# The sorted expert stage: 104 of its steps put into engine loops of eight, and four gather buffers in place of eight

## The chip, the cores and the metric

The kernel runs on one core of one Trainium2 chip. Its metric is the device time of one execution in microseconds (us). The core has five engines, each with its own instruction stream: TensorE (PE; its weight loads are listed apart as PEld), VectorE (DVE), ScalarE (ACT), GpSimd (POOL) and SyncE (SP, which here only issues transfers). They wait for one another by semaphores. An engine's sequencer reads its stream: it hands operations to the engine, and itself does the waits, the register arithmetic, the loads of a number into a register and the branches. In the profile those have a "q" behind the engine's name (PEldq, SPq).

## The reference

A decoder of two layers on 64 sequences of 128 tokens with 128 features: self attention, cross attention and experts, twice. The change lies in the experts of the first layer. Cut to what matters:

```
def _L0_ffn_ref(x, Wg, W1, W2, W3):              # E = 8 experts, H = 352, D = 128
    scores = xt @ Wg.T
    topk_scores, topk_idx = jax.lax.top_k(scores, 2)
    gate = jax.nn.silu(jnp.einsum('td,ehd->teh', xt, W1))
    up = jnp.einsum('td,ehd->teh', xt, W2)
    y = jnp.einsum('teh,edh->ted', gate * up, W3)
    w = jnp.einsum('tke,tk->te', onehot, topk_scores)
    out = jnp.einsum('te,ted->td', w, y)
x = x + _L0_ffn_ref(_layernorm(x), ...)
```

Each token goes to its two best experts of eight, and the two results are added with the two scores as weights.

## The kernel before

The kernel is a row of stages. The stage before this one (wide cross attention, `cross_attention_wide`) also picks each token's two experts and writes the token's row into a table in device memory, sorted by expert (`f0_rows_in`). `sparse_experts` (line 1137) then works on blocks of 128 rows of one expert: `ALL` = 2 x 64 + 7 = 135 blocks, in an order that is worked out on the chip. Three lists in on-chip memory say what block b is: `at_row` its first row in the table, `at_up` and `at_down` the offset of its expert in the weights. Sixteen groups of four sequences (`EACH` = 4, `LISTS` = 16) are sorted one after another, so that after `done_by(j)` = 8j + 15 blocks the rows of group j are all done.

One step t of the stage, in each engine's own order, works on several blocks at once (lags `UP` = 2, `TURN` = 3, `DOWN` = 4):

- SyncE (lines 1209 to 1220) loads the row number of block t (`values_load`), waits until the x buffer is free, and loads the block's 128 rows into one of four buffers `xin`; then it loads the row number of block t-5, waits for its result and writes it into a second table (`f0_rows_out`).
- TensorE (lines 1233 to 1262) does the up products of block t-2 (loads the offset at line 1235; three matmuls each for two weight matrices, each split in a high and a low part, lines 1242 to 1244), the down product of block t-4 (offset at line 1246, three matmuls in two passes each, line 1251), the transpose of the rows of block t (line 1257) and three transposes of the activation of block t-3 (line 1262).
- ScalarE takes silu of the up product (line 1277), the high part of the transposed rows (1281) and the transposed activation (1285).
- VectorE multiplies (line 1371), makes the low part of the rows (1375) and copies the result out of the accumulator (1380). At every second step it combines one sequence: `combine` (line 1319) adds the two gathered results with their weights (line 1322) and takes the statistics of the sum (1324).
- GpSimd (lines 1289 to 1308) waits for each group until its blocks are written, gathers the two results of each sequence with indirect transfers (line 1304) into one of `RING` = 8 buffers `yg`, and works out the scalars of the norm for a group that is combined.

All of this is written out: the Python loop over t runs when the program is made, so every step has instructions of its own, with constants for the wait values, the buffer addresses and the places in the lists. The offsets that come out of the lists are in registers already. GpSimd's loop is written out too, and is not touched. Three other stages (`run_slots`, line 52) use engine loops: `Fori` at line 60 repeats a body of four or eight steps, with a register i in place of the constants. Their loop code shows under line 60, their waits under line 70 (`wait`, the helper which leaves out a wait for nothing) and under their own lines.

Of the kernel before, what the change touches and what calls it, by code (L numbers as in the profile page):

```python
# [22 lines left out]
P = 128  # L23
# [1113 lines left out]
def sparse_experts(c):  # L1137
# [6 lines left out]
    EACH = 4  # L1144
    LISTS = B // EACH
    ALL = 2 * B + E - 1
    RING = 8
    HALF = 12582912.0
    ctx, sb, ps, sem = stage_scope(c)
    with ctx:  # L1150
# [26 lines left out]

        names = ("raw_in", "w3_in", "plan_in", "split_hi", "split_lo", "late", "own",
                 "value_ready", "list_ps", "listed", "xT_ps", "hi_ready", "lo_ready", "g_ps", "u_ps", "sg_ready", "act_ready",
                 "aT_ps", "aT_ready", "y_ps", "y_ready", "padded", "added")  # L1180
        (raw_in, w3_in, plan_in, split_hi, split_lo, late, own,
         value_ready, list_ps, listed, xT_ps, hi_ready, lo_ready, g_ps, u_ps, sg_ready, act_ready,
         aT_ps, aT_ready, y_ps, y_ready, padded, added) = (sem(n) for n in names)
        gathered = [sem(f"gathered{n}") for n in range(RING)]
        got_in = [sem(f"got_in{n}") for n in range(4)]
        sent = [sem(f"sent{n}") for n in range(4)]
# [8 lines left out]

            return min(2 * EACH * (j + 1) + E - 1, ALL)

        def combine_at(t):

            return [EACH * j + r for j in range(LISTS) for r in range(EACH) if done_by(j) + 8 + 2 * r == t]  # L1200

        @block.sync
        def _(sp):
            sp.dma_start(plan[:, :], c.inp["late_f0_plan"]).then_inc(plan_in, 16)
            sp.dma_start(raw[1][:, :], c.inp["late_f0_2"]).then_inc(raw_in, 16)
            sp.dma_start(w3[:, :], c.inp["late_f0_3"].rearrange("p e k d -> p (e k d)")).then_inc(w3_in, 16)
            sp.wait_ge(listed, 1)
            sp.wait_ge(late, 2 * 16 * EACH)
            for b in range(ALL + DOWN + 1):
                if b < ALL:  # L1210
                    row = nc.values_load(at_row[0:1, b:b + 1], engines=[sp.engine], min_val=0, max_val=last_row,
                                         skip_runtime_bounds_check_because="a block's number is below that of the regions' blocks")
                    wait(sp, xT_ps, b - 3)
                    sp.dma_start(xin[:, b % 4, :], xr[bass.ds(row, P), :]).then_inc(got_in[b % 4], 16)
                o = b - DOWN - 1
                if o >= 0:
                    row = nc.values_load(at_row[0:1, o:o + 1], engines=[sp.engine], min_val=0, max_val=last_row,
                                         skip_runtime_bounds_check_because="a block's number is below that of the regions' blocks")
                    sp.wait_ge(y_ready, o + 1)
                    sp.dma_start(yr[bass.ds(row, P), :], yo[:, o % 4, :]).then_inc(sent[o % 4], 16)  # L1220

        @block.tensor
        def _(pe):
# [6 lines left out]
            pe.wait_ge(listed, 1)  # L1230
            pe.wait_ge(split_lo, 2)
            pe.wait_ge(w3_in, 16)
            for t in range(ALL + DOWN):
                if 0 <= (b := t - UP) < ALL:
                    up = nc.values_load(at_up[0:1, b:b + 1], engines=[pe.engine], min_val=0, max_val=(E - 1) * H,
                                        skip_runtime_bounds_check_because="the expert's number is 0 to 7 before it is scaled")
                    pe.wait_ge(hi_ready, b + 1)
                    pe.wait_ge(lo_ready, b + 1)
                    for w, bank, taken, ready in ((0, ps_g, sg_ready, g_ps), (1, ps_u, act_ready, u_ps)):
                        wait(pe, taken, b - 1)  # L1240
                        out = bank[b % 2][:, 0:H]
                        nc.tensor.matmul(out, x_hi[:, b % 2, :], w_hi[w][:, bass.ds(up, H)], start=True, stop=False)
                        nc.tensor.matmul(out, x_hi[:, b % 2, :], w_lo[w][:, bass.ds(up, H)], start=False, stop=False)
                        nc.tensor.matmul(out, x_lo[:, b % 2, :], w_hi[w][:, bass.ds(up, H)], start=False, stop=True).then_inc(ready, 1)
                if 0 <= (b := t - DOWN) < ALL:
                    down = nc.values_load(at_down[0:1, b:b + 1], engines=[pe.engine], min_val=0, max_val=(E - 1) * 3 * D,
                                          skip_runtime_bounds_check_because="the expert's number is 0 to 7 before it is scaled")
                    pe.wait_ge(aT_ready, b + 1)
                    wait(pe, y_ready, b)
                    for j in range(3):  # L1250
                        ins = nc.tensor.matmul(ps_y[:, 0:D], aT[:, b % 2, j * P:j * P + P], w3[:, bass.ds(down + j * D, D)],
                                               start=j == 0, stop=j == 2)
# [5 lines left out]
                if 0 <= (b := t - TURN) < ALL:  # L1258
                    pe.wait_ge(act_ready, b + 1)
                    wait(pe, aT_ready, b)  # L1260
                    for j in range(3):
                        ins = nc.tensor.transpose(ps_t[:, j * P:j * P + P], act_in[:, b % 2, j * P:j * P + P], c.ident[:, :])
                    ins.then_inc(aT_ps, 1)

        @block.scalar
        def _(act):
            for n in range(2):
                if n == 1:
                    act.wait_ge(raw_in, 16)
                nc.scalar.activation(w_hi[n][:, :], raw[n][:, :], ACT.Copy).then_inc(split_hi, 1)  # L1270
            act.wait_ge(padded, 1)
            nc.scalar.activation(warm[:, :], act_in[:, 0, H:H + 1], ACT.Silu)
            for t in range(ALL + DOWN):
                if 0 <= (b := t - UP) < ALL:
                    act.wait_ge(g_ps, b + 1)
                    wait(act, act_ready, b - 1)
                    nc.scalar.activation(sg[:, b % 2, :], ps_g[b % 2][:, 0:H], ACT.Silu).then_inc(sg_ready, 1)
                if t < ALL:
                    act.wait_ge(xT_ps, t + 1)
                    wait(act, u_ps, t - 1)  # L1280
                    nc.scalar.activation(x_hi[:, t % 2, :], ps_x[t % 2][:, 0:P], ACT.Copy).then_inc(hi_ready, 1)
                if 0 <= (b := t - TURN) < ALL:
                    act.wait_ge(aT_ps, b + 1)
                    wait(act, y_ps, b - 1)
                    nc.scalar.activation(aT[:, b % 2, :], ps_t[:, 0:3 * P], ACT.Copy).then_inc(aT_ready, 1)

        @block.gpsimd
        def _(pool):
# [21 lines left out]
        def _(dve):  # L1310
# [54 lines left out]
            done = 0  # L1365
            for t in range(ALL + DOWN):
                if 0 <= (b := t - UP) < ALL:
# [3 lines left out]
                    nc.vector.tensor_tensor(act_in[:, b % 2, 0:H], sg[:, b % 2, :], ps_u[b % 2][:, 0:H], ALU.mult).then_inc(act_ready, 1)  # L1371
                if t < ALL:
                    dve.wait_ge(hi_ready, t + 1)
                    wait(dve, u_ps, t - 1)
                    nc.vector.tensor_tensor(x_lo[:, t % 2, :], ps_x[t % 2][:, 0:P], x_hi[:, t % 2, :].bitcast(F32),
                                            ALU.subtract).then_inc(lo_ready, 1)
                if 0 <= (b := t - DOWN) < ALL:
                    dve.wait_ge(y_ps, b + 1)
                    wait(dve, sent[b % 4], 16 * (b // 4))
                    nc.vector.tensor_copy(yo[:, b % 4, :], ps_y[:, 0:D]).then_inc(y_ready, 1)  # L1380
                for i in combine_at(t):
                    combine(i)
                    done += 1
            for i in range(done, B):
                combine(i)


def attention_over_heads(c):
# [1277 lines left out]
```

## Time and profile before

| | |
|---|---|
| median of 3 runs | 3332.81 us (3332.43 to 3334.53) |
| profiled execution, its own time | 3332.43 us |
| its span, first to last instruction | 3330.6 us |
| mean granted TensorE clock | 0.953 |
| TensorE, VectorE, ScalarE, GpSimd busy | 87%, 68%, 60%, 54% of the span |
| instruction transfers, queue 8 and queue 14 | 174 and 104 |

The span is what one profiled execution took from its first to its last instruction. The page gives averages over all stages; a stage is read from the view of windows, which cuts the span in stretches, and a single line from the view of its instructions, which gives how many there are, their shortest, median and longest duration in ns, and when the first and the last of them started. The sequencers' instructions are in that view alone. The list stage runs its 135 steps from about 1425 to 1742 us.

### The profile page before, as it was taken

The page shows a single profiled execution, that of the slowest core. Times are in us where ns is not written, and L with a number is a line of the kernel's source. Part 1 is how long each engine was busy: PE and PEld are TensorE (multiplying, and loading weights), DVE is VectorE, ACT ScalarE, POOL GpSimd, SP SyncE. Part 2 cuts the span into 40 slices and gives each one's busy share as a digit, 9 for nine tenths or more (in the row PEclk, how much of TensorE's full clock was granted, in tenths as well). Part 3 has the DMA queues.
Part 4 walks back from the last instruction along what each step waited for, and adds up shares of the span by engine and source line. Part 5 has one row for each costly group of instructions (what it writes and reads, how often), then busy time and mean ns, then how long its engine had stood idle before and what let it go on. Part 6 is the DMA issues. An engine that isn't in the chain of part 4 may idle for free. (4 is left out here: it accounts for less than half of the span.)

```text
span 3330.6 us, 76283 instructions
## 1 busy us (share of the span) xinstructions
PE 2888.1 (87%) x25090; PEld 2399.3 (72%) x25090; DVE 2267.0 (68%) x4922; ACT 1999.2 (60%) x4290; POOL 1788.4 (54%) x3184
## 2 busy tenths in 40 slices
PE   5999999799999999589986999974788888888886
PEld 4666666588888888489875777763577777777774
DVE  4777777467766766456656999976767677676542
ACT  3556555476666666345544666654767776776662
POOL 2232231346666666626667777734656656666552
PEclk9999999899999999899998999985999999999998
DMA  4444444100000000123321000000000000000000
GB/s 137 127 134 134 134 131 125 59 2 9 13 13 13 13 13 14 54 73 84 89 78 35 0 0 0 0 1 0 1 4 4 5 8 4 4 8 5 7 5 10
DMA packets 205098, 129.07 MB, mean 39 GB/s; under 512 B 14254, under 2 KB 197524, under 8 KB 204180
## 3 DMA queue, kind: packets, MB, share of 16 engines
q1 hardware_dynamic: 196628, 108.57, 11.5%
q0 software_dynamic: 8192, 16.79, 1.7%
q8 instruction: 174, 2.85, 0.4%
q14 instruction: 104, 0.85, 0.1%
HBM read 34.82 MB, written 90.51 MB: 38 GB/s over the span
## 5 line engine op out<-in xcount | busy, mean ns | idle before, releaser
L2138 POOL TENSOR_TENSOR x_sq<-x_e 128x1232 f32<-128x1232 f32 x64 | 143.3, 2240 | 265.6 <-DVE x_t_sq L2293 261.8
L1508 POOL TENSOR_TENSOR a_qk<-a_qkv 128x2048 f32<-128x2048 f32 x64 | 235.2, 3676 | 58.0 <-ACT a_qkv L1483 55.1
L1441 PE MATMUL a_ps_s<-a_qk,w_ident 128*128 128x256 f32 x1024 | 236.3, 384 | 24.0 <-POOL a_qk L1508 23.9
L960 POOL TENSOR_TENSOR x_p<-x_p,x_rz 128x1232 f32<-128x1232 f32 x64 | 143.9, 2248 | 169.4 <-DVE x_rz L1069 169.4
L1441 PEld LDWEIGHTS a_ps_s<-a_qk,w_ident 128*128 128x128 f32 x1024 | 191.8, 192 | 53.3 <-issue 21.3
L1490 ACT ACTIVATE a_r<-a_o,w_a_rows 128x128 f32<-128x128 f32 x512 | 220.8, 523 | 2.1 <-DVE a_o L1540 2.1
L199 POOL TENSOR_TENSOR a_four<-stats 128x4 f32<-128x4 f32 (+1 forms) x47 | 9.6, 204 | 384.1 <-DVE stats L529 270.0
L1304 POOL DMA_INDIRECT f_yg<-f_rows_out,f_index x128 | 124.0, 969 | 136.8 <-issue 71.2
L512 DVE TENSOR_REDUCE a_nmax<-a_ps_s 128x4 f32<-128x512 f32 x256 | 159.0, 684 | 40.9 <-PE a_ps_s L317 40.9
L2027 ACT ACTIVATE x_pT<-x_ps_s 77x512 f32<-77x512 f32 x256 | 142.2, 588 | 72.2 <-PE x_ps_s L1909 72.0
L1076 DVE TENSOR_REDUCE x_top<-x_ps_s 128x16 f32<-128x1232 f32 x64 | 91.3, 1426 | 114.3 <-PE x_ps_s L700 114.1
L837 ACT ACTIVATE x_uu_hi<-x_ps_u 128x308 fp32r<-128x308 f32 x256 | 101.9, 423 | 110.9 <-PE x_ps_u L700 110.8
L421 ACT ACTIVATE a_e<-a_ps_s 128x512 f32<-128x512 f32 x256 | 152.5, 600 | 24.0 <-PE a_ps_s L333 24.0
L1459 PEld LDWEIGHTS a_ps_y<-w_a_o,a_r 128*128 128x128 f32 x1024 | 123.5, 196 | 57.4 <-issue 39.8
L2133 POOL TENSOR_TENSOR x_d<-x_d,x_g 128x1232 f32<-128x1232 f32 x64 | 143.8, 2248 | 28.6 <-ACT x_g L2092 28.6
L1459 PE MATMUL a_ps_y<-w_a_o,a_r 128*128 128x128 f32 x1024 | 131.9, 283 | 25.9 <-DVE x L1555 24.7
L1909 PE MATMUL x_ps_s<-w_ident,x_d 128*77 128x128 f32 x1024 | 146.6, 282 | 6.1 <-DVE x_d L2286 6.0
L1530 DVE TENSOR_TENSOR a_ev<-a_ps_e,a_qkv 128x2048 f32<-128x2048 f32 x64 | 146.0, 2281 | 5.3 <-ACT a_ps_e L1497 3.0
L1909 PEld LDWEIGHTS x_ps_s<-w_ident,x_d 128*77 128x77 f32 x1024 | 126.9, 154 | 29.2 <-issue 19.2
L1536 DVE TENSOR_REDUCE a_ps_e<-a_ev 128x128 f32<-128x2048 f32 x64 | 143.1, 2236 | 0.0
L991 POOL DMA_INDIRECT f_rows_in<-f_xr,f_where x120 | 121.0, 1008 | 39.6 <-issue 28.6
L1007 DVE TENSOR_TENSOR x_uu_lo<-x_ps_u,x_uu_hi 128x308 fp32r<-128x308 f32 x256 | 110.8, 472 | 43.8 <-ACT x_uu_hi L837 43.3
(552 smaller groups left out, 9822.1 us busy)
## 6 DMA issues: line engine op xcount, KB each, us to landing
f_rows_in<-a_zeros SPq DMA_DIRECT2D x31, 1088.0 KB, 5.4
f_rows_out<-a_zeros SPq DMA_DIRECT2D x31, 1088.0 KB, 8.8
f_xin<-f_rows_in SPq DMA_DIRECT2D x135, 64.0 KB
f_rows_out<-f_yo SPq DMA_DIRECT2D x135, 64.0 KB
out<-x SPq DMA_DIRECT2D x16, 256.0 KB, 2.3
f_raw<-in_late_f SPq DMA_DIRECT2D x2, 1408.0 KB, 5.7
w_ctx<-in_ctx SPq DMA_DIRECT2D x1, 2464.0 KB
f_rows_in<-f_xr,f_where POOLq DMA_INDIRECT x128, 2.3
```

The lines of the kernel that those rows point to most:

```text
L421: nc.scalar.activation(e[:, u % 2, GROUP * g:GROUP * g + GROUP, :], ps_s[g][:, :].rearrange("p (t q) -> p t q", t=GROUP), ACT.Exp, scale=s ...
L512: nc.vector.tensor_reduce(nmax[:, GROUP * g:GROUP * g + GROUP], ps_s[g][:, :].rearrange("p (t k) -> p t k", t=GROUP), AX.X, ALU.max, negat ...
L960: nc.gpsimd.tensor_tensor(wide, wide, rz[:, :].unsqueeze(2).broadcast_to([P, HEADS, K]), ALU.mult).then_inc(p_ready, 1)
L1441: ins = nc.tensor.matmul(ps_s[u % 2][:, 0:HEADS * HEADS], c.ident[:, :], qk[:, u % 2, k, :, :], start=k == 0, stop=k == HD - 1)
L1459: ins = nc.tensor.matmul(ps_y[:, 0:D], r[:, u % 2, k, :, :], c.w["a1_o"][:, k, :], start=k == 0, stop=k == HD - 1)
L1490: ins = nc.scalar.activation(r[:, u % 2, :, :, a], o[:, u % 2, :, :].rearrange("p h d -> p d h"), ACT.Copy, scale=c.w["a1_rows"][:, a:a + 1])
L1508: nc.gpsimd.tensor_tensor(qk[:, u % 2, :, :, :], qkv[:, u, 0, :, :].unsqueeze(3).broadcast_to(full), qkv[:, u, 1, :, :].unsqueeze(2).broad ...
L1530: nc.vector.tensor_tensor(ev[:, :, :, :], weights_of(u).unsqueeze(2).broadcast_to(n), qkv[:, u, 2, :, :].unsqueeze(1).broadcast_to(n), ALU ...
L1536: nc.vector.tensor_reduce(sums_of(u), ev[:, :, :, :], AX.X, ALU.add).then_inc(sums_done, 1)
L1909: ins = nc.tensor.transpose(ps_s[0:K, r, j * P:j * P + P], d[:, spread % RING, r, j, :], c.ident[:, :])
L2133: nc.gpsimd.tensor_tensor(wide, wide, g[:, a, b, :].unsqueeze(2).broadcast_to([P, HEADS, K]), ALU.mult).then_inc(dg_ready, 1)
L2138: nc.gpsimd.tensor_tensor(sq[:, :, :], e[:, s % 2, :, :], e[:, s % 2, :, :], ALU.mult).then_inc(sq_ready, 1)
```

## The change

`sparse_experts` alone changes. Steps 0 to 23 and 128 to 150 stay written out; steps 24 to 127 become 13 turns of a loop of eight steps, on SyncE, TensorE, ScalarE and VectorE, each with its own loop register. `slot(t, k, i)` is one step: t is a number, or i x 8 + k within a loop; k picks the buffers. Wait values, places in the lists, and on VectorE the sequence that is combined, its weights and its statistics, come from i. The order of the instructions within a step is the same; the combinations stand at the same steps, except that the last six, which followed the steps, now have steps of their own (up to 150) with nothing else in them. The semaphore of `combine` is now one of its own (`summed`), counted from the sequence's number. The gather buffers go from eight to four, so GpSimd's wait (line 1302, `wait(pool, added, i - RING + 1)`) is for the combination four sequences back.

```
-    RING = 8
+    RING = EACH
+    TURNS = 2 * EACH
...
-        def combine_at(t):
-
-            return [EACH * j + r for j in range(LISTS) for r in range(EACH) if done_by(j) + 8 + 2 * r == t]
+        BEHIND = done_by(0) + TURNS
+        FIRST = -(-BEHIND // TURNS) * TURNS
+        TURNED = ALL - ALL % TURNS
+        ENDED = done_by(LISTS - 1) + 2 * TURNS
+
+        def run_blocks(eng, slot):
+
+            for t in range(FIRST):
+                slot(t, t, None)
+            with eng.Fori(FIRST // TURNS, TURNED // TURNS) as i:
+                for k in range(TURNS):
+                    slot(i * TURNS + k, k, i)
+            for t in range(TURNED, ENDED):
+                slot(t, t, None)
+
+        def block_of(t, i, lag):
+
+            return t - lag if i is not None or 0 <= t - lag < ALL else None
+
+        def fourth(k, i, lag):
+
+            return (k - lag) // 4 + (0 if i is None else 2 * i)
...
-            for b in range(ALL + DOWN + 1):
-                if b < ALL:
-                    row = nc.values_load(at_row[0:1, b:b + 1], engines=[sp.engine], min_val=0, max_val=last_row,
+            def slot(t, k, i):
+                if (b := block_of(t, i, 0)) is not None:
+                    row = nc.values_load(at_row[0:1, bass.ds(b, 1)], engines=[sp.engine], min_val=0, max_val=last_row,
...
                     wait(sp, xT_ps, b - 3)
-                    sp.dma_start(xin[:, b % 4, :], xr[bass.ds(row, P), :]).then_inc(got_in[b % 4], 16)
+                    sp.dma_start(xin[:, k % 4, :], xr[bass.ds(row, P), :]).then_inc(got_in[k % 4], 16)
...
+            run_blocks(sp, slot)
...
-            for t in range(ALL + DOWN):
-                if 0 <= (b := t - UP) < ALL:
-                    up = nc.values_load(at_up[0:1, b:b + 1], engines=[pe.engine], min_val=0, max_val=(E - 1) * H,
+            def slot(t, k, i):
+                if (b := block_of(t, i, UP)) is not None:
+                    u = (k - UP) % 2
+                    up = nc.values_load(at_up[0:1, bass.ds(b, 1)], engines=[pe.engine], min_val=0, max_val=(E - 1) * H,
...
-                if t < ALL:
-                    pe.wait_ge(got_in[t % 4], 16 * (t // 4 + 1))
-                    wait(pe, lo_ready, t - 1)
-                    nc.tensor.transpose(ps_x[t % 2][:, 0:P], xin[:, t % 4, :], c.ident[:, :]).then_inc(xT_ps, 1)
+                if (b := block_of(t, i, 0)) is not None:
+                    pe.wait_ge(got_in[k % 4], 16 * fourth(k, i, 0) + 16)
+                    wait(pe, lo_ready, b - 1)
+                    nc.tensor.transpose(ps_x[k % 2][:, 0:P], xin[:, k % 4, :], c.ident[:, :]).then_inc(xT_ps, 1)
...
-            def combine(i):
-                dve.wait_ge(gathered[i % RING], 32 * (i // RING + 1))
+            def combine(s, r, j):
+                dve.wait_ge(gathered[r], 32 * j + 32)
                 for n in range(2):
-                    after(nc.vector.scalar_tensor_tensor(out=c.x[:, i, :], in0=yg[:, i % RING, n, :], scalar=c.f0_weight[:, n, i:i + 1],
-                                                         in1=c.x[:, i, :], op0=ALU.mult, op1=ALU.add))
-                nc.vector.bn_stats(c.stats[:, i, :], c.x[:, i, :]).then_inc(added, 1)
+                    nc.vector.scalar_tensor_tensor(out=c.x[:, s, :], in0=yg[:, r, n, :], scalar=c.f0_weight[:, n, bass.ds(s, 1)],
+                                                   in1=c.x[:, s, :], op0=ALU.mult, op1=ALU.add).then_inc(summed, 1)
+                    dve.wait_ge(summed, 2 * s + n + 1)
+                nc.vector.bn_stats(c.stats[:, s, :], c.x[:, s, :]).then_inc(added, 1)
...
+                j, r = divmod(k - BEHIND, TURNS)
+                if r % 2 == 0 and (i is not None or 0 <= j < LISTS):
+                    j = j if i is None else i + j
+                    combine(j * EACH + r // 2, r // 2, j)
```

## Rows read from the trace of the kernel before

**Rows 1.** The page, busy us and share of the span, by engine.

```profile
PE 2888.1 (87%) x25090; PEld 2399.3 (72%) x25090; DVE 2267.0 (68%) x4922; ACT 1999.2 (60%) x4290; POOL 1788.4 (54%) x3184
```

**Rows 2.** Windows, steps 24 to 127: PE, PEld, DVE, ACT, POOL busy, clock, DMA.

```profile
1475.07:1718.23 243.16, 235.76 (x1666) 216.87 (x1666) 147.41 (x469) 128.13 (x313) 148.98 (x297) 1.00 0.31 86
```

**Rows 3.** Timeline of TensorE in one step: start, us, line, operation.

```profile
1603.03 0.42 PE L1242 MATMUL f_ps_g<-f_w_hi,f_x_hi 128*128 x1
...
1604.10 0.85 PE L1251 MATMUL f_ps_y<-f_w,f_aT 128*128 x6
```

**Rows 4.** Line views, 1479.5 to 1481.7, TensorE's queue: count, ns, first and last start.

```profile
L1242 PEldq FUSED_REGOPS  x2: 42/42/42, 1479.6 to 1481.6; - x2
L1242 PEldq ALU_OP  x1: 32/32/32, 1479.8 to 1479.8; - x1
L1243 PEldq ALU_OP  x2: 32/32/32, 1479.7 to 1479.9; - x2
L1246 PEldq TENSOR_LOAD <-f_at_down x1: 301/301/301, 1480.0 to 1480.0; - x1
L70 PEldq EVENT_SEMAPHORE  x5: 51/51/51, 1479.5 to 1481.5; - x5
L1251 PEldq FUSED_REGOPS  x3: 42/51/51, 1480.5 to 1480.8; - x3
L1235 PEldq TENSOR_LOAD <-f_at_up x1: 299/299/299, 1481.1 to 1481.1; - x1
```

**Rows 5.** Waits, steps 24 to 127: us in total, times, longest.

```profile
PEld f_ps_x L1257 <- DMA f_xin<-f_rows_in: 9.8, 18, 1.0
...
PEld f_ps_g L1242 <- issue: 7.7, 29, 0.4
...
PE f_ps_x L1257 <- DMA f_xin<-f_rows_in: 6.1, 12, 0.8
```

**Rows 6.** DMA, steps 24 to 127; DMA, 1496.0 to 1498.7; waits, 1496 to 1499.

```profile
q8 instruction: 18, 0.29, 0.5%
...
q8 instruction: 1, 0.02, 3.0%
...
PEld f_ps_x L1257 <- DMA f_xin<-f_rows_in: 1.0, 1, 1.0
```

**Rows 7.** Line views, one turn of the second attention's loop (1959.7 to 1987.2).

```profile
L70 PEldq ALU_OP  x5: 32/32/36, 1960.0 to 1969.5; - x5
L1446 PEldq ALU_OP  x3: 32/32/32, 1969.7 to 1981.8; - x3
L1456 PEldq ALU_OP  x1: 32/32/32, 1961.5 to 1961.5; - x1
L60 PEldq FUSED_REGOPS  x1: 44/44/44, 1959.9 to 1959.9; - x1
```

**Rows 8.** TensorE's branches, first and wide attention; windows of one turn of each.

```profile
L60 PEldq COMPARE_BRANCH  x11: 76/208/247, 142.6 to 486.0; - x11
L60 PEldq COMPARE_BRANCH  x5: 83/3850/3986, 941.1 to 1319.5; - x5
211.20:245.60 34.40, 32.45 (x410) 23.84 (x410) 26.38 (x76) 20.41 (x46) 10.18 (x41) 1.00 0.47 130
1036.50:1131.90 95.40, 91.88 (x803) 82.15 (x802) 64.97 (x136) 60.98 (x131) 61.45 (x105) 0.98 0.04 13
```

**Rows 9.** Steps 24 to 127: SyncE's address instructions for the x load; its waits.

```profile
L1214 SPq FUSED_REGOPS  x104: 37/37/42, 1476.4 to 1717.3; - x104
L1214 SPq MOVE f_xin<-f_rows_in x104: 29/29/29, 1476.8 to 1717.4; - x104
SPq L1220 <- DVE f_yo L1380: 66.8, 98, 1.7
```

**Rows 10.** Timeline, 1732 to 1738, of VectorE and of GpSimd: combination, gather.

```profile
1732.12 0.77 DVE L1322 SCALAR_TENSOR_TENSOR x<-f_yg,f_weight,x 128x128 f32<-128x128 f32 x2
1737.17 0.95 POOL L1304 DMA_INDIRECT f_yg<-f_rows_out,f_index  x1 [0.30 <-issue]
```

More of the change, by code:

```diff
@@ L1179, in sparse_experts @@
                  "value_ready", "list_ps", "listed", "xT_ps", "hi_ready", "lo_ready", "g_ps", "u_ps", "sg_ready", "act_ready",
-                 "aT_ps", "aT_ready", "y_ps", "y_ready", "padded", "added")
+                 "aT_ps", "aT_ready", "y_ps", "y_ready", "padded", "summed", "added")
         (raw_in, w3_in, plan_in, split_hi, split_lo, late, own,
          value_ready, list_ps, listed, xT_ps, hi_ready, lo_ready, g_ps, u_ps, sg_ready, act_ready,
-         aT_ps, aT_ready, y_ps, y_ready, padded, added) = (sem(n) for n in names)
+         aT_ps, aT_ready, y_ps, y_ready, padded, summed, added) = (sem(n) for n in names)
         gathered = [sem(f"gathered{n}") for n in range(RING)]
@@ L1208, in _ @@
             sp.wait_ge(late, 2 * 16 * EACH)
[L1209 to L1211 removed]
+            def slot(t, k, i):
+                if (b := block_of(t, i, 0)) is not None:
+                    row = nc.values_load(at_row[0:1, bass.ds(b, 1)], engines=[sp.engine], min_val=0, max_val=last_row,
                                          skip_runtime_bounds_check_because="a block's number is below that of the regions' blocks")
                     wait(sp, xT_ps, b - 3)
[L1214 to L1217 removed]
+                    sp.dma_start(xin[:, k % 4, :], xr[bass.ds(row, P), :]).then_inc(got_in[k % 4], 16)
+                if (b := block_of(t, i, DOWN + 1)) is not None:
+                    u = (k - DOWN - 1) % 4
+                    row = nc.values_load(at_row[0:1, bass.ds(b, 1)], engines=[sp.engine], min_val=0, max_val=last_row,
                                          skip_runtime_bounds_check_because="a block's number is below that of the regions' blocks")
[L1219 to L1220 removed]
+                    sp.wait_ge(y_ready, b + 1)
+                    sp.dma_start(yr[bass.ds(row, P), :], yo[:, u, :]).then_inc(sent[u], 16)
+            run_blocks(sp, slot)
         @block.tensor
@@ L1240, in _ @@
                         wait(pe, taken, b - 1)
[L1241 to L1246, printed above, removed]
+                        out = bank[u][:, 0:H]
+                        nc.tensor.matmul(out, x_hi[:, u, :], w_hi[w][:, bass.ds(up, H)], start=True, stop=False)
+                        nc.tensor.matmul(out, x_hi[:, u, :], w_lo[w][:, bass.ds(up, H)], start=False, stop=False)
+                        nc.tensor.matmul(out, x_lo[:, u, :], w_hi[w][:, bass.ds(up, H)], start=False, stop=True).then_inc(ready, 1)
+                if (b := block_of(t, i, DOWN)) is not None:
+                    u = (k - DOWN) % 2
+                    down = nc.values_load(at_down[0:1, bass.ds(b, 1)], engines=[pe.engine], min_val=0, max_val=(E - 1) * 3 * D,
                                           skip_runtime_bounds_check_because="the expert's number is 0 to 7 before it is scaled")
@@ L1250, in _ @@
                     for j in range(3):
-                        ins = nc.tensor.matmul(ps_y[:, 0:D], aT[:, b % 2, j * P:j * P + P], w3[:, bass.ds(down + j * D, D)],
+                        ins = nc.tensor.matmul(ps_y[:, 0:D], aT[:, u, j * P:j * P + P], w3[:, bass.ds(down + j * D, D)],
                                                start=j == 0, stop=j == 2)
                     ins.then_inc(y_ps, 1)
-                if t < ALL:
-                    pe.wait_ge(got_in[t % 4], 16 * (t // 4 + 1))
-                    wait(pe, lo_ready, t - 1)
-                    nc.tensor.transpose(ps_x[t % 2][:, 0:P], xin[:, t % 4, :], c.ident[:, :]).then_inc(xT_ps, 1)
-                if 0 <= (b := t - TURN) < ALL:
+                if (b := block_of(t, i, 0)) is not None:
+                    pe.wait_ge(got_in[k % 4], 16 * fourth(k, i, 0) + 16)
+                    wait(pe, lo_ready, b - 1)
+                    nc.tensor.transpose(ps_x[k % 2][:, 0:P], xin[:, k % 4, :], c.ident[:, :]).then_inc(xT_ps, 1)
+                if (b := block_of(t, i, TURN)) is not None:
+                    u = (k - TURN) % 2
                     pe.wait_ge(act_ready, b + 1)
@@ L1261, in _ @@
                     for j in range(3):
-                        ins = nc.tensor.transpose(ps_t[:, j * P:j * P + P], act_in[:, b % 2, j * P:j * P + P], c.ident[:, :])
+                        ins = nc.tensor.transpose(ps_t[:, j * P:j * P + P], act_in[:, u, j * P:j * P + P], c.ident[:, :])
                     ins.then_inc(aT_ps, 1)
+            run_blocks(pe, slot)
         @block.scalar
@@ L1272, in _, with slot @@
             nc.scalar.activation(warm[:, :], act_in[:, 0, H:H + 1], ACT.Silu)
-            for t in range(ALL + DOWN):
-                if 0 <= (b := t - UP) < ALL:
+            def slot(t, k, i):
+                if (b := block_of(t, i, UP)) is not None:
+                    u = (k - UP) % 2
                     act.wait_ge(g_ps, b + 1)
                     wait(act, act_ready, b - 1)
[L1277 to L1282, printed above, removed]
+                    nc.scalar.activation(sg[:, u, :], ps_g[u][:, 0:H], ACT.Silu).then_inc(sg_ready, 1)
+                if (b := block_of(t, i, 0)) is not None:
+                    act.wait_ge(xT_ps, b + 1)
+                    wait(act, u_ps, b - 1)
+                    nc.scalar.activation(x_hi[:, k % 2, :], ps_x[k % 2][:, 0:P], ACT.Copy).then_inc(hi_ready, 1)
+                if (b := block_of(t, i, TURN)) is not None:
                     act.wait_ge(aT_ps, b + 1)
                     wait(act, y_ps, b - 1)
-                    nc.scalar.activation(aT[:, b % 2, :], ps_t[:, 0:3 * P], ACT.Copy).then_inc(aT_ready, 1)
+                    nc.scalar.activation(aT[:, (k - TURN) % 2, :], ps_t[:, 0:3 * P], ACT.Copy).then_inc(aT_ready, 1)
+            run_blocks(act, slot)
         @block.gpsimd
@@ L1364, in _, with slot @@
             dve.wait_ge(padded, 1)
-            done = 0
-            for t in range(ALL + DOWN):
-                if 0 <= (b := t - UP) < ALL:
+            def slot(t, k, i):
+                if (b := block_of(t, i, UP)) is not None:
+                    u = (k - UP) % 2
                     dve.wait_ge(sg_ready, b + 1)
@@ L1370, in _ @@
                     wait(dve, aT_ps, b - 1)
[L1371 to L1375, printed above, removed]
+                    nc.vector.tensor_tensor(act_in[:, u, 0:H], sg[:, u, :], ps_u[u][:, 0:H], ALU.mult).then_inc(act_ready, 1)
+                if (b := block_of(t, i, 0)) is not None:
+                    u = k % 2
+                    dve.wait_ge(hi_ready, b + 1)
+                    wait(dve, u_ps, b - 1)
+                    nc.vector.tensor_tensor(x_lo[:, u, :], ps_x[u][:, 0:P], x_hi[:, u, :].bitcast(F32),
                                             ALU.subtract).then_inc(lo_ready, 1)
-                if 0 <= (b := t - DOWN) < ALL:
+                if (b := block_of(t, i, DOWN)) is not None:
+                    u = (k - DOWN) % 4
                     dve.wait_ge(y_ps, b + 1)
[L1379 to L1385, printed above, removed]
+                    wait(dve, sent[u], 16 * fourth(k, i, DOWN))
+                    nc.vector.tensor_copy(yo[:, u, :], ps_y[:, 0:D]).then_inc(y_ready, 1)
+                j, r = divmod(k - BEHIND, TURNS)
+                if r % 2 == 0 and (i is not None or 0 <= j < LISTS):
+                    j = j if i is None else i + j
+                    combine(j * EACH + r // 2, r // 2, j)
+            run_blocks(dve, slot)
 def attention_over_heads(c):
```

## The prediction

> **What bounds the kernel now.** I read the busy line of the page first: TensorE is the busiest engine of the whole program at 87% [rows 1]. That is an average, so I cut the list stage out with the view of windows. Its steps 24 to 127, the ones that become loop turns, take 243.16 us, and in them TensorE is busy 235.76 us at full granted clock, VectorE 147.41, ScalarE 128.13 and GpSimd 148.98 [rows 2]. One step is 243.16 / 104 = 2.338 us. So this stage is TensorE's, and the other three have 0.9 us or more of each step free.
>
> A busy TensorE has two halves, the array and the sequencer that feeds it, and the reader should ask which one is full. The array: six up matmuls go from 1603.03 to 1604.10, 0.18 us each with the gap ahead of the first, and six passes of the down product take 0.85 [rows 3]; with four transposes of the same kind as a down pass a step is about 1.07 + 10 x 0.115 = 2.2 us with that gap, some 2.1 without. The sequencer: I took one of the fastest steps, 1479.6 to 1481.6, and asked for each line's queue instructions [rows 4]. There are 13: four address computations for the up product, three for the down product, four waits (the fifth of that row closes the step before) and two loads of an expert's offset from the lists. They start 0.1 us after one another, and the loads hold the queue some 0.35 each (1480.0 to the first address at 1480.5 has a wait in between). So 11 x 0.12 + 2 x 0.36 = 2.04 us: the sequencer has no slack in a fast step. Both halves are full at about 2.05 us; the mean of 2.338 is 0.29 above.
>
> Of those 0.29 us (30 us in 104 steps), 9.8 are 18 waits of the first transpose for its x rows, and 7.7 are "issue" ahead of the up product, which is the sequencer being late [rows 5]. The 18 x waits have a cause that the change touches: in the same stretch there are 18 instruction transfers of 16 KB on queue 8 [rows 6], one per 5.8 steps. Around 1496.2 one of them runs, and in that window the transpose waits 1.0 us for its rows [rows 6]. The code of TensorE, streamed past once, holds up the x load.
>
> **The change part by part.** *Loop on TensorE.* The work of a step is the same: the same matmuls, the same seven address computations, the same waits. What is new is that everything which was a constant now hangs on the turn i. To price it I read a loop that exists, the attention stage with four steps per turn: its code has 32 waits per turn on 11 different values, from four times the turn minus 7 to plus 3, and one turn shows ten register instructions besides the counter: 1 + 5 + 3 + 1 [rows 7]. So a value costs one instruction of 32 to 44 ns and is then reused. In the new turn TensorE needs the 11 values 8i-4 to 8i+6, two values for the x load's four semaphores, and an address in the lists for each of 16 loads, with 32i once: 11 + 2 + 16 + 1 = 30. At the spacing of plain register instructions in rows 4 (0.1; I take 0.11) that is 3.3 us per turn. The end of a turn: a register instruction that counts, and a branch of 0.208 us [rows 8]; with the gaps around them about 0.4 us. Together 3.7 us per turn, 0.46 per step, and no cover, since the sequencer was full: 2.05 + 0.46 = 2.51 us. The array now idles 0.4 us per step, so its own small delays no longer add.
>
> *What goes.* With the code held in the loop the 16 KB transfers stop in the 104 steps; and a step longer by 0.2 us gives the x load, which is issued two steps ahead, 0.4 us more. Both take the 9.8 us of x waits away, and the 7.7 us of "issue" are in the 2.51 already. Of the remaining 13 us I keep a third, 0.04 us per step, as spread. That makes 2.55 us, and (2.55 - 2.338) x 104 = +22 us.
>
> The Trainium skill ("Runtime: NRT & Kernel Launch", Instruction fetch mechanics) says that fetching is hidden by the slow issue of instructions. By that rule nothing would come off for it and the sum would be +32; the waits beside the transfers speak against it, and I go by them.
>
> *SyncE.* Each of its two transfers per step has FUSED_REGOPS and MOVE of 37 and 29 ns for its row; the loop adds the same kind of instruction for a list address twice and two wait values, some 0.3 us at 0.075 each with a gap (an estimate from these two rows). It waits 66.8 us over 98 times for the result it sends, 0.64 us per step [rows 9]: this covers it. Without that cover the x load would be late by up to 0.3 us per step, which the 0.4 us above take up.
>
> *VectorE and ScalarE* add a dozen values per turn each, VectorE also the addresses of four combinations, together some 43 instructions or 0.5 us per step at 0.1 each, most of it while an operation runs or waits. VectorE has (243.16 - 147.41) / 104 = 0.92 us free. What would be late next is its copy of the result, which the next down product waits for; TensorE reaches that wait later by its own added instructions. I take 0. If the cover failed, up to 0.2 us per step.
>
> *Four buffers instead of eight.* The gathers of a list now wait for the combination four sequences back. The nearest case is the last list but one: its fourth gather pair starts at 1737.17, and the combination which frees that buffer started at 1732.12 [rows 10]: 4 us to spare. Later by nothing; GpSimd's own list wait sets it. The order of combinations and the tail after step 127 stay.
>
> **Bounds of the unknown.** No row shows a list load whose address is in a register. Below, the address rides in the load for nothing: 13 instructions, without 32i, (13 x 0.11 + 0.4) / 8 = 0.23, 2.05 + 0.23 + 0.04 = 2.32 us, -2 us. Above, it needs two, as the transfers of SyncE do [rows 9]: 46 instructions, 0.68, 2.77 us, +45; with spread of 0.1 more, +55. I take one, because every address of a matmul in rows 4 takes one and those too lie in on-chip memory.
>
> **Sum.** The profiled execution took 3332.43 us by its own time (its span is 3330.6), 0.4 below the median of 3332.81. 3332.4 + 22 = 3354.4; beside the median 3354.8. I say 3355.
>
> **Rivals.** *Two instructions per list address:* as above, 3332.8 + 45 = 3378. For it: the rows of SyncE; against it: there the address is in device memory. *Cheap addresses:* -2 to +5, no change to be measured (0.2%, 6.7 us, is what this measurement can tell).
>
> *Faster:* the sequencer's register instructions would slip under the waits it already makes, so that 0.46 us shrinks below what stops with the code transfers. Place: the queue between the last transpose and the up product, and the one stop at the x rows. Price: all the x waits go, 9.8 us by the feeding half and 15.9 by both [rows 5], so 3317 to 3323. It decides if fewer than some 10 of the 30 instructions land on the path. For it: the mean step is 0.29 above the fast one, so waits exist. Against it: the sequencer's 13 instructions follow each other without a stop in the fast step, and the waits sit in 18 of 104 steps.
>
> *The turn does not stay on chip:* the branch of TensorE took 3.85 us in the wide attention stage, against 0.208 in the first, 11 and 5 branches each [rows 8]. There the turn has 802 weight loads and as many matmuls, in the first stage 410 each. The new turn has 8 x 16 = 128 of each and some 140 queue instructions, well below the smaller. If it were fetched again each time, 12 x 3.85 = 46 us come on top of the 22: 3400. The same page and section of the Trainium skill says that a taken branch to code outside the window held on chip stalls for a fetch. By that rule, the trace agrees in one stage and the size decides.
>
> **How the numbers follow.** One instruction per address, sequencer bound: 0.58 (own range 3343 to 3367). Two per address or spread at the upper bound: 0.16. Cheap addresses: 0.11, of which 0.02 faster. Faster: 0.12. Fetched each turn: 0.03. The range leaves out most of the faster case's lower half and the 3400: 3320 to 3388. Faster by over 0.2% has the 0.12 and 0.02 of the cheap case; within 0.2% 0.11, as 0.02 of the first case fall there; slower 0.75.
>
> **What would show it.** Steps 24 to 127 at 2.5 to 2.6 us, TensorE's busy share there near 85%; about 30 more register instructions per turn in its queue, 13 branches near 0.2 us; no 16 KB transfer within the loop; the x waits gone; "issue" as what ends TensorE's idle time. I am wrong if the step stays at 2.3 or less with these instructions in place, for then the sequencer was not the bound, or if idle time is ended by another engine's semaphore.

## The result and the profile after

| | before | after |
|---|---|---|
| median | 3332.49 us (29 runs) | 3340.8 us (28 runs) |
| profiled execution, own time | 3332.43 us | 3348.12 us |
| its span | 3330.6 us | 3346.3 us |

The kernel became slower: ratio 1.0023, 95% interval 1.0016 to 1.0029, some 5 to 10 us. The forecast was +22: right in sign, and 14 us too high.

The busy line of the page after (busy us, share of the span) has hardly moved against [rows 1], so it tells nothing:

```profile
PE 2914.3 (87%) x25090; PEld 2410.9 (72%) x25091; DVE 2266.5 (68%) x4922; ACT 2002.4 (60%) x4290; POOL 1792.7 (54%) x3184
```

The two profiled spans differ by 15.7 us, more than the medians do. The view of windows says where; its columns are those of [rows 2]. Cut in three, before the list stage, the stage and behind it, the kernel before gives

```profile
0.00:1425.00 1425.00, 1274.12 (x12976) 1048.16 (x12976) 959.20 (x2343) 830.29 (x1764) 655.81 (x1472) 0.97 0.23 66
1425.00:1742.00 317.00, 307.64 (x2158) 283.48 (x2158) 183.49 (x579) 165.69 (x403) 169.31 (x337) 0.99 0.29 82
1742.00:3330.00 1588.00, 1306.35 (x9956) 1067.64 (x9956) 1124.29 (x2003) 1003.23 (x2123) 963.32 (x1376) 0.93 0.02 5
```

and the kernel after

```profile
1425.00:1751.00 326.00, 316.80 (x2154) 281.88 (x2154) 185.00 (x577) 166.10 (x404) 166.96 (x328) 0.99 0.28 78
1751.00:3346.00 1595.00, 1317.33 (x9963) 1076.19 (x9962) 1122.48 (x2007) 1005.37 (x2124) 967.05 (x1385) 0.92 0.02 6
```

The stage took 9 us more. The 7 us behind it fall in code that is the same in both, at a granted clock of 0.92 against 0.93: that is this one execution, not the change. From here on only steps 24 to 127 are compared. In the kernel after they are the loop, and the same view of them (to be laid beside [rows 2]) reads

```profile
1477.47:1728.69 251.22, 245.44 (x1665) 215.67 (x1665) 148.58 (x468) 128.12 (x312) 147.46 (x297) 1.00 0.29 82
```

251.22 us against 243.16, +8.06, or 2.416 us per step against 2.338. Nearly all of the change's time is here. The view of DMA queues of that stretch shows one code transfer on queue 8 where [rows 6] has 18, and in the view of waits the x rows are gone; what ends TensorE's idle time is "issue", 104 times, where [rows 5] had 29:

```profile
q8 instruction: 1, 0.02, 0.0%
```

```profile
PEld f_ps_g L1267 <- issue: 25.9, 104, 0.7
```

For the price of the loop I read one turn, 1592.36 to 1611.68, line by line: all of TensorE's queue instructions that were not in the written-out steps, and the ends of the turn (name, count, shortest, median and longest ns, first and last start):

```profile
L1208 PEldq COMPARE_BRANCH  x1: 208/208/208, 1592.4 to 1592.4; - x1
L1208 PEldq FUSED_REGOPS  x1: 68/68/68, 1592.6 to 1592.6; - x1
...
L70 PEldq ALU_OP  x1: 32/32/32, 1593.3 to 1593.3; - x1
...
L1260 PEldq FUSED_REGOPS  x7: 42/42/42, 1595.2 to 1609.3; - x7
L1262 PEldq ALU_OP  x7: 32/32/36, 1593.1 to 1609.7; - x7
...
L1272 PEldq ALU_OP  x6: 32/32/32, 1598.6 to 1610.4; - x6
L1272 PEldq FUSED_REGOPS  x2: 37/42/46, 1593.9 to 1596.2; - x2
...
L1281 PEldq FUSED_REGOPS  x2: 46/46/46, 1594.8 to 1604.3; - x2
```

That is 1 + 1 + 7 + 7 + 8 + 2 = 26 value and address instructions, and the count and the branch. The other instructions of the turn are the 13 per step of [rows 4]. Then I added up, over the whole loop, the time from the start of each queue instruction to the start of the next one, and did the same for the kernel before:

| us of TensorE's queue, steps 24 to 127 | before | after |
|---|---|---|
| standing at the x rows (above 0.13 us per step) | 19.0 | 0 |
| the 13 instructions of a step | 224.2 | 212.7 |
| values and addresses (25 per turn) | 0 | 32.5 |
| end of turn: count, branch, first address | 0 | 6.1 |
| sum | 243.2 | 251.2 |

The result is in this table: the loop adds 38.6 us of sequencer work and takes away 19.0 of x waits and 11.5 of smaller ones. 212.7 / 104 is 2.045 us per step, the time of the fast step of [rows 4]: in the loop the sequencer hardly ever stands still, it is simply full.

### The profile page after: what moved, and what is told of

It is laid out like the page before. It is cut to its first block and busy times, and to the rows that moved or that the text cites. A ratio compares the mean times of both kernels' runs of the same rounds, so it can differ in the third digit from the quotient of the medians.

```text
span 3346.3 us, 77524 instructions
## 1 busy us (share of the span) xinstructions
PE 2914.3 (87%) x25090; PEld 2410.9 (72%) x25091; DVE 2266.5 (68%) x4922; ACT 2002.4 (60%) x4290; POOL 1792.7 (54%) x3184
```

## The experiments

All ratios are to the kernel before, on the same chip. Steps are those of the traces, 24 to 127 (loop time / 104).

**e1 and e2: which engine's loop?** The helper below writes every step out; e1 uses it for SyncE, ScalarE and VectorE (only TensorE loops), e2 for TensorE alone (the other three loop). Both have four gather buffers.

```
+        def run_straight(eng, slot):
+            for t in range(ENDED):
+                slot(t, t, None)
e1: -  run_blocks(sp, slot)    +  run_straight(sp, slot)      # and act, dve
e2: -  run_blocks(pe, slot)    +  run_straight(pe, slot)
```

> The loop is kept on TensorE alone; SyncE, ScalarE and VectorE run the same steps written out, with four gather buffers. Theory 1 (TensorE's sequencer sets the step: its 26 added register instructions and the branch per turn are the whole loss): the 104 looped steps take 251 us as in the changed kernel, 2.41 us each, and the time is +8 us against the kernel before, 5 to 11. Theory 2 (the loops of the other engines, SyncE's above all, slow the chain of a step): the loss is gone, -10 to +2.

> The other half: SyncE, ScalarE and VectorE loop, TensorE's steps are written out as before, four gather buffers. Theory 1: steps of 2.33 us as before, the 18 transfers of TensorE's code and the waits for x beside them are all back; time within 3 us of the kernel before. Theory 2: +5 to +11.

e1: 3341.72 us, ratio 1.0021 (1.0012 to 1.003). e2: 3337.31 us, 1.0004 (0.9995 to 1.0014). The windows of the loop, e1 and then e2:

```profile
1473.76:1725.36 251.60, 245.58 (x1666) 215.66 (x1666) 148.12 (x467) 128.11 (x312) 147.36 (x297) 1.00 0.30 82
```

```profile
1475.33:1717.79 242.46, 237.01 (x1667) 217.03 (x1666) 147.98 (x469) 128.04 (x312) 147.36 (x296) 1.00 0.32 86
```

TensorE's loop alone gives 251.60, the whole loss; without it the stretch takes 242.46, as before. The loops of SyncE, ScalarE and VectorE and the smaller ring cost nothing that can be measured, as forecast. In e2 the queue still stands at the x rows for 19.3 us.

**e3: is the sequencer on the path?** The kernel before with three more queue instructions per step, waits for things long done.

```
+   pe.wait_ge(listed, 1);   pe.wait_ge(w3_in, 16)       # ahead of the up product
+   pe.wait_ge(split_lo, 2); pe.wait_ge(split_hi, 2)     # ahead of the down product
+   pe.wait_ge(raw_in, 16);  pe.wait_ge(plan_in, 16)     # ahead of the transpose of x
```

> The kernel before, with three more wait instructions per step in TensorE's stream (six waits on semaphores that have been full since the stage began; two ahead of the up product, two ahead of the down product, two ahead of the transpose). Nothing else is changed. Theory 1 (the sequencer is the bound): 3 x 0.105 to 0.125 us = 0.32 to 0.37 per step come on, the waits for x (0.09 to 0.15 per step) go under them: +0.2 to +0.3 us on each of 135 steps, +27 to +40 us. Theory 3 (the sequencer has slack, register work slips under waits, and the loop's loss is its branch alone): under +8 us.

3360.72 us, ratio 1.0069 (1.0054 to 1.0083), at or a little under the low end of what was expected. The step is 2.549 us:

```profile
1481.91:1747.01 265.10, 254.02 (x1665) 216.55 (x1665) 148.53 (x470) 128.17 (x313) 146.94 (x296) 1.00 0.29 79
```

Three instructions per step that wait for nothing add 22 us to this stretch (265.10 - 243.16): the sequencer is the bound. In the queue they take 33 us (312 at 0.106), so 11 us of stops have gone in exchange. The x waits have not, against what I expected. In this run the wait for the x rows is a queue instruction of its own (line 1261), which starts when the rows are there; the queue stands ahead of it for 12.8 us, after 19.0 before. The views of waits and of DMA queues agree (the profile puts the first row down to "issue", since the weight load itself no longer waits for the rows):

```profile
PEld f_ps_x L1263 <- issue: 7.7, 13, 1.4
PE f_ps_x L1263 <- DMA f_xin<-f_rows_in: 5.4, 10, 1.2
```

```profile
q8 instruction: 20, 0.33, 0.5%
```

So a step of 2.55 us does not hide the x load while 20 code transfers run beside it.

**e4 and e5: what are the x waits worth, and does the loop get that?** e4 is the kernel before, with x loaded two blocks earlier into eight buffers; e5 is the kernel after with the same.

```
-        xin = sb("xin", [P, 4, D])
+        xin = sb("xin", [P, 8, D])            # and eight semaphores got_in
...
-                    wait(sp, xT_ps, b - 3)
+                for x in ((0, 1, 2) if b == 0 else (b + 2,)):
...
+                    wait(sp, xT_ps, x - 7)
```

> The kernel before, written out, with SyncE loading x two blocks earlier into eight buffers in place of four. TensorE's code still streams in. Theory 1 (the 16 KB transfers hold up an x load that is just in time): the waits of the first transpose for x go, 9.8 to 16 us of 104 steps, 10 to 20 us of the stage; the steps of 2.8 to 3.4 us vanish. Theory 3 (the waits for x only stand where TensorE would stop anyway): the time moves by less than 4 us.

> The changed kernel with SyncE loading x two blocks earlier into eight buffers, as in the fourth run. Theory 1 (in the loop the queue of TensorE sets the step, and the waits for x have gone with the code transfers): nothing is left to win, within 4 us of the changed kernel, so +5 to +11 against the kernel before, steps of 2.40 to 2.42 us. Theory 2 (the loop still waits for x, SyncE's register work in it): it falls by 10 us or more, to or below the kernel before.

e4: 3313.26 us, ratio 0.9933 (0.992 to 0.9946), 21 us faster than before by the medians, just past the expected range. e5: 3336.82 us, 1.0016 (1.0006 to 1.0026), as expected of Theory 1. The loop stretches, e4 and then e5:

```profile
1471.26:1698.75 227.49, 227.49 (x1665) 216.69 (x1665) 147.11 (x469) 128.41 (x313) 147.39 (x297) 1.00 0.34 92
```

```profile
1471.43:1721.44 250.01, 245.00 (x1666) 215.69 (x1666) 148.66 (x469) 127.92 (x313) 146.99 (x297) 1.00 0.30 82
```

With no x waits on either side the loop costs 250.01 - 227.49 = 22.5 us. So the +8 of the change is a loss of 22.5 and a gain of 14.5, and an earlier x load alone gains 15.7 in this stretch (243.16 - 227.49), without a loop. I had taken 9.8 us for the x waits from [rows 5]. That view counts what the array idles; the sequencer stood at the x rows for 19.0 us in 31 steps, and a full sequencer does not make that up. One such stop in the kernel before: the wait ahead of the transpose of x and the one behind it are 0.47 us apart (1601.88 and 1602.35 in the trace), and usually 0.13. The line view of that moment, L70 and then the transpose's weight load:

```profile
L70 PEldq EVENT_SEMAPHORE  x2: 51/51/51, 1601.9 to 1602.3; - x2
...
L1257 PEld LDWEIGHTS f_ps_x<-w_ident,f_xin x1: 138/138/138, 1602.4 to 1602.4; 128*128 128x128 f32 x1
```

**e6, e7, e8 and e11: fewer list loads.** A block's up and down offset come from one load of its expert's number, kept in a register: e11 in the kernel before, e7 in e4, e6 in the kernel after, e8 in e5 (there ten loads per turn, as blocks of the turn before have to be loaded again).

```
-   up = nc.values_load(at_up[0:1, b:b + 1], ...)
+   held[b] = nc.values_load(at_up[0:1, b:b + 1], ..., max_val=E - 1)     # the plain number
+   up = held[b] * H
...
-   down = nc.values_load(at_down[0:1, b:b + 1], ...)
+   down = held.pop(b) * (3 * D)
```

> The changed kernel with the expert's number loaded once per block and kept in a register for the down product two steps later; the first two steps of a turn load it again, so 10 loads per turn in place of 16. The offsets are made from it within the address computations, whose count stays. Theory 1: 6 x (0.36 + 0.1) = 2.8 us per turn go from TensorE's queue, 19.3 to 16.5 us; the array's 8 x 2.1 = 16.8 us is then the bound, and x, which was just in time at 2.3 us per step, may be waited for: steps of 2.1 to 2.3 us, -5 to -25 us against the kernel before. Theory 3 (the queue is not the bound, the branch and its stop are): steps stay above 2.38, +4 or more.

> The kernel before, written out, with one load of the expert's number per block and x loaded two blocks ahead. Theory 1: the queue needs 2.00 - 0.36 = 1.64 us per step, so the array is the only bound at 2.05 to 2.1 us: 11 to 18 us of 135 steps below the fourth run, -31 to -39 against the kernel before. Theory 3: no better than the fourth run, -21.

> Both with the loop: the changed kernel, 10 loads per turn, x two blocks ahead. Theory 1: the queue needs about 16.5 us per turn, the array 16.6 to 16.8, with one branch stop per turn: steps of 2.08 to 2.2 us, -20 to -35 against the kernel before; the loop then costs 0 to 8 us against the same two edits written out, since its queue work is under the array. Theory 3: +4 or more, as the sixth.

> The kernel before with one list load per block (the down offset worked out from the expert's number held since the up product), x loaded as before. It has e6's shorter queue without e6's loop, so the 18 code transfers of 16 KB stay. In e6, at 2.334 us per step and one such transfer, the queue stands at the x rows for 3.5 us in 104 steps; in the kernel before, at 2.338 us and 18 transfers, for 19.1. Theory 'code transfers hold up the x load': the x stops stay at 15 us or more, 18 transfers, the step at 2.28 to 2.34 us, 0 to 6 us under the kernel before. Rival 'the sequencer alone': the stops shrink with the shorter queue, the step falls to 2.15 to 2.2 as in e7, 15 to 20 us under the kernel before.

| | x lead | TensorE | us | ratio (95%) | step, us | at the x rows, us |
|---|---|---|---|---|---|---|
| e6 | as before | loop | 3332.84 | 1.0000 (0.9989 to 1.001) | 2.334 | 3.5 |
| e8 | two more | loop | 3327.31 | 0.9982 (0.9971 to 0.9993) | 2.321 | 0.2 |
| e11 | as before | written out | 3330.92 | 0.9989 (0.998 to 0.9997) | 2.378 | 28.9 |
| e7 | two more | written out | 3307.39 | 0.9928 (0.9913 to 0.9942) | 2.152 | 0.1 |

e6, e7 and e8 gained less than I had expected. The load that was taken out stood right ahead of the down product's wait for `y_ready`: there is one accumulator `ps_y`, so VectorE must have copied the last result out of it first. Without the load the sequencer gets there sooner and stands at that wait instead. From the end of the queue instruction ahead to the start of the wait, 7.0 us pass in the 104 steps of e4 and 45.8 in those of e7; the load had taken 0.36 us per step, 37 us. In e7, and in e11, the sequencer goes on 0.04 us behind the end of the copy in every one of the 104 steps, in e6 and e8 in 77 and 78 of them, in the kernel after in none. (The down product's other wait, for ScalarE's activation `aT_ready`, comes with its first address and is met 0.02 us after the copy, so the two hold together.) One step of e7, VectorE's copy and then the wait:

```profile
1603.09 0.28 DVE L1383 COPY f_yo<-f_ps_y 128x128 f32<-128x128 f32 x1
```

```profile
L70 PEldq EVENT_SEMAPHORE  x1: 51/51/51, 1603.4 to 1603.4; - x1
```

In e11 the x load comes on top. Its waits are

```profile
PEld f_ps_x L1258 <- DMA f_xin<-f_rows_in: 14.5, 22, 2.0
PE f_ps_x L1258 <- DMA f_xin<-f_rows_in: 10.2, 17, 1.9
```

Part of the shorter queue turned into more waiting for x here: the sequencer's time at the x rows rose from 19.0 to 28.9 us, and the profiled stretch came out longer than before (247.32 us); by the median a gain of 2 us is left. e6, at the same mean step as the kernel before but with one code transfer instead of 18, stands there for 3.5. SyncE's loop is no reason, for e2 has it and stands for 19.3. So with x loaded just in time the code transfers of TensorE hold it up. In the kernel before 14.2 of the 19.0 us are stops that end within 4 us of a transfer's start, and these 4 us make up 30% of the stretch. For e6, e7 and e8 this is not the reason: an earlier x load takes only 1.4 us off e6's stretch (e8).

**e9 and e10: the place of an instruction.** In e7's trace the sequencer starts the up product's last address at 1602.94 and the down product's wait at 1603.41. When I planned these runs I took that wait for long met, and the sequencer for too far ahead of the array; it is the wait for VectorE's copy, which ended at 1603.37, as the lines above show. Later the list load is late, and the array waits for the next up product. e9 (from e7) and e10 (from e8) move the load of the next block's expert to that standstill; nothing else changes.

```
     # between the up and the down product of step t
+    if 0 <= (b := t - UP + 1) < ALL:
+        held[b] = nc.values_load(at_up[0:1, b:b + 1], ...)     # was ahead of the up product of step t + 1
```

> As e7 (written out, one list load per block, x two blocks earlier), but the load of the next block's expert stands between the up and the down product of this step instead of ahead of the next up product. In the trace of e7 the sequencer stands still 0.35 us between the last address of the up product and the wait of the down product (1603.06 to 1603.41) although that wait is long met: it is ahead of the array and goes no further. Then the load (0.37 to 0.39 us) comes among the down passes, and behind the four transposes the array waits for the sequencer. Theory 'place decides': in the standstill the load costs nothing, the step goes from 2.152 to 2.05 to 2.10 us, 5 to 10 us under e7, ratio to before 0.989 to 0.991. Rival 'the sum of the queue decides': the same instructions, the same 2.15 us, ratio 0.992 to 0.994.

> As e8 (in the loop, ten list loads per turn, x two blocks earlier), with the expert of steps 1 to 7 of a turn loaded between the up and the down product of the step ahead of it. Place decides: e8's 2.321 us per step fall to 2.15 to 2.25, 7 to 18 us under e8, 3309 to 3320 us; the step at each branch stays near 2.7 us. Sum decides: 2.32 us per step, 3327 us.

e9: 3308.27 us, ratio 0.992 (0.9907 to 0.9933): not told apart from e7's 0.9928 (0.9913 to 0.9942). e10: 3326.76 us, 0.9982 (0.9973 to 0.9991), as e8. I had expected 5 to 10 us for e9 and 7 to 18 for e10. The traces say what happened; e9's loop stretch, and then e10's:

```profile
1473.81:1694.93 221.12, 221.12 (x1666) 213.20 (x1665) 146.96 (x468) 127.34 (x312) 147.66 (x296) 1.00 0.35 95
```

```profile
1477.05:1716.09 239.04, 229.60 (x1666) 213.21 (x1665) 148.47 (x468) 126.09 (x313) 147.17 (x297) 1.00 0.31 86
```

In e9 TensorE counts as never idle: 2.126 us per step, nearly every one 2.12. (It counts so in e4 too, at 2.187 us: the ends of matmuls are modelled.) The array can do a step in 2.08, the shortest steps of e7; e7 at 2.152 was within 8 us of that, so there was little left to win. By the trace, what holds e9 at 2.12 is a round through three engines, with the down product's waits at its end: in all 104 steps the sequencer goes on 0.04 us behind the copy. In one round: transpose of x at 1600.77, its high part (ScalarE) at 1601.07, its low part (VectorE) at 1601.38, behind it in VectorE's order the copy, done at 1601.87 (ScalarE's activation at 1601.89), the sequencer's wait at 1601.91, the first down pass at 1602.17, and the next transpose of x at 1602.89, 2.12 us after the first. In e10 five of eight steps are at 2.12 too; the three at the branch take 2.79, 2.64 and 2.37 in the mean, 1.44 us over. Its timeline of TensorE around one branch (at 1604.65; start, us, line, idle time before it):

```profile
1604.79 0.27 PE L1300 MATMUL f_ps_x<-w_ident,f_xin 128*128 128x128 f32 x1
1604.90 0.49 PE L1306 MATMUL f_ps_t<-w_ident,f_act 128*128 128x128 f32 x3
1605.80 0.42 PE L1282 MATMUL f_ps_g<-f_w_hi,f_x_hi 128*128 x1 [0.41 <-DVE f_x_lo L1428]
...
1607.34 0.93 PE L1294 MATMUL f_ps_y<-f_w,f_aT 128*128 x6 [0.31 <-issue]
...
1608.46 0.41 PE L1282 MATMUL f_ps_g<-f_w_hi,f_x_hi 128*128 x1
```

Behind the branch the sequencer has the first address, a list load and the waits' values to do before the first up matmul, two more list loads before the down product, and two again in the step after. (The profile names VectorE for the 0.41 us; the queue's wait for it started 0.10 us behind the instruction ahead of it and held nobody, so the sequencer was the last.) 239.04 - 221.12 = 17.9 us is what the loop of eight still costs here, with x early and the loads moved.

## Why the prediction was right in sign and too high

*TensorE's sequencer is the bound, with 13 instructions in 2.05 us.* Shown: 2.045 us in the loop, and e3. I gave the array about 2.05 as well; its shortest steps take 2.08 (e7).

*The loop's added instructions land on the path.* Shown by e1 against e2, and by e5 against e4 where no x wait clouds it.

*30 register instructions at 0.11 and 0.4 for the end, 3.7 us per turn.* This is the step that failed, in size: it is 26 and not 30 (the count of values came from another loop, and some were shared here), at 32.5 us / 323 = 0.10 and not 0.11, and the whole turn's extra is 38.6 / 13 = 2.97 us. Over 13 turns this is 9.5 us too much.

*A third of the unexplained 13 us stays as spread, 0.04 us per step.* Wrong: 4.2 us that are not there. The spread of [rows 2] was x waits and small stops of the written-out code; a full loop has neither, each turn takes the same 19.3 us. Together 9.5 + 4.2 is the miss of 14, all but a rounding.

*The x waits go.* They did, to zero. The sum had started from the fast step, so their size didn't enter it, but I held them for 9.8 us and they were 19.0. For the cause I named two: the code transfers stop, and the longer step gives the load more time. e3 parts them: its steps are longer than those of the kernel after (2.549 us, and 2.426 without its x stops, against 2.416), but with 20 transfers the queue still stands at the x rows for 12.8 us. The longer step took at most 6.2 of the 19.0, and e6 against the kernel before shows the transfers' part at an equal step. The rule of the Trainium skill ("Runtime: NRT & Kernel Launch", Instruction fetch mechanics) that fetching hides behind the slow issue of instructions holds for the sequencer's own supply here (e9 has 18 transfers and no step over 2.18 us), but not for the x load, which had no time to spare: 28.9 us at the x rows in e11 with 18 transfers, 3.5 in e6 with one.

*SyncE, ScalarE, VectorE, four buffers: nothing.* Shown by e2, 1.0004. The wait that I had named as next, for VectorE's copy, is met 0.23 us or more ahead of the sequencer in the kernel after. It ends within 0.06 us of the sequencer's going on in 41 of the 104 steps of the kernel before, and in every step once the queue is shorter (e7).

*One instruction per list address.* Right: 7 + 8 address instructions for the 16 loads, the first address being the turn's own instruction (L1208). The rival with two is out.

*The turn stays on chip.* Right: its branches, over the whole loop, are near 0.2 us, and the last, not taken, 0.076:

```profile
L1208 PEldq COMPARE_BRANCH  x13: 76/208/227, 1495.6 to 1727.7; - x13
```

*The rival "faster"* had its mechanism partly right: 30.5 us of stops did go (19.0 and 11.5), three times its price for the x waits at the feeding half. It lost because nearly all of the 26 instructions landed on the path.

## What to carry to other kernels

Before an engine's steps are put into a loop, count its sequencer's instructions per step: where they fill the step, each value, address and branch of the loop is paid in full (here 3 us per turn of eight steps, 38.6 us of queue time; net of the small stops that went, 22.5 us where neither side waits for x), and on the engines with slack here it cost nothing measurable. A gain that comes with such a change may be had alone: four more x buffers, without any loop, gave 0.9933 (e4); one list load per block and its better place add nothing that the medians tell apart (e7 0.9928, e9 0.992). Count a wait at a full sequencer by how long the queue stands at it, not by how long the array idles. And before you shorten a queue, ask which wait it will reach sooner: here the load that went became time at the down product's waits for VectorE and ScalarE.

## What was not expected of the hardware

A standstill of the sequencer with TensorE busy can be a wait for another engine, and the view of waits does not list it: it counts idle time of the array. In e9 the moved list load, itself 0.3 us, is followed by the next queue instruction only 0.77 us after its start on average, since the queue stands there until VectorE's copy and ScalarE's activation are done; the same load behind the down passes in e7 keeps 0.43. A load within such a wait is hidden. An earlier copy alone would win little here, as the activation is ready only 0.02 us behind it; neither was tried.

In written-out code one register instruction in 56 (13 of 728) keeps the queue for 0.28 to 0.30 us instead of 0.12, most of them 13 to 14 us apart, the pace of the 18 code transfers in 243 us; in the loop it is 1 of 1076. That the transfers cause it was not tried.
